# Output product of an attention kernel: from one f32 matmul to three one-pass matmuls of high and low parts, in six of eight units

## What was changed

`project` of units 0 to 5 no longer makes one f32 matmul of 512 columns, but three one-pass matmuls (`F32R`) that add up in the same bank: high weights by high output, low weights by high output, high weights by low output. ScalarE makes the high part of the weights once, in the start, and POOL the low part. In each of the units 2 to 7, ScalarE makes the high part of `oT` between the exponentials of steps 2 and 3, and POOL subtracts it from `oT` to get the low part, right after its sum of step 2. The two parts lie in the space of the low keys of the first pair of heads, which are done by then. The product of unit 6 stays one f32 matmul, and that of unit 7, which has its own form, is untouched. A tile of the feed-forward part (`x2` of the first half), which nothing uses, is dropped to make room.

```diff
+        oT_hi, oT_lo = (k_lo[:, 0, i * BANK:(i + 1) * BANK] for i in range(2))
+        wo_hi, wo_lo = (sb(n, [P, PAIRS, D], F32R) for n in ("wo_hi", "wo_lo"))
...
@@ POOL
-            for i in range(2, 4 + EARLY):
+            for i in range(2, 4):
+                first_low(i)
+            wait(pool, wo_hi_made, 1)
+            G.tensor_tensor(wo_lo[:], wo_sb[:], wo_hi[:].bitcast(F32), ALU.subtract).then_inc(wo_lo_made, 1)
+            for i in range(4, 4 + EARLY):
                 first_low(i)
...
+            def low_output(n):
+                wait(pool, o_hi_made, n + 1)
+                G.tensor_tensor(oT_lo, oT[:], oT_hi.bitcast(F32), ALU.subtract).then_inc(o_lo_made, 1)
+
             for n in range(NU):
                 if n >= 2:
                     normalize(n - 2)
                 for t in range(1, JT if n < LAST else POOL_LAST + 1):
                     sum_step(n, t)
+                    if n >= 2 and t == 2:
+                        low_output(n - 2)
                     if 4 <= n <= 6 and t == 4:
                         residual(n - 4)
@@ ScalarE
+            def high_output(n):
+                wait(act, o_made, n + 1)
+                A.copy(oT_hi, oT[:]).then_inc(o_hi_made, 1)
...
             for j in range(1, IT):
                 v_copy(j)
+            act.wait_ge(wo_landed, 32)
+            A.copy(wo_hi[:], wo_sb[:]).then_inc(wo_hi_made, 1)
             make_high(0)
...
+                    if j == 2 * g and n >= 2 and part == 1:
+                        high_output(n - 2)
                     if j == 2 * g and g in BETWEEN:
                         make_high(BETWEEN[g])
@@ TensorE
             def project(n):
-                wait(pe, o_made, n + 1)
-                T.matmul(ps_misc, wo_sb[:, UNITS[n][0], :], oT[:], start=True, stop=True).then_inc(out_mm, 1)
+                if n == LAST - 1:
+                    wait(pe, o_made, n + 1)
+                    T.matmul(ps_misc, wo_sb[:, UNITS[n][0], :], oT[:], start=True, stop=True).then_inc(out_mm, 1)
+                    return
+                pair = UNITS[n][0]
+                wait(pe, wo_lo_made, 1)
+                wait(pe, o_hi_made, n + 1)
+                T.matmul(ps_misc, wo_hi[:, pair, :], oT_hi, start=True, stop=False)
+                T.matmul(ps_misc, wo_lo[:, pair, :], oT_hi, start=False, stop=False)
+                wait(pe, o_lo_made, n + 1)
+                T.matmul(ps_misc, wo_hi[:, pair, :], oT_lo, start=False, stop=True).then_inc(out_mm, 1)
```

More of the change, by code:

```diff
@@ L222, in __init__ @@
                 if q == 0:
-                    self.yn, self.x2, self.x2b = (take(n, IT, D) for n in ("yn", "x2", "x2b"))
+                    self.yn, self.x2b = (take(n, IT, D) for n in ("yn", "x2b"))
                     self.h2T = take("h2T", BANK)
@@ L266, in build_adaln @@
             "den_mm", "den_copied", "inv_made", "rden_made", "rden_landed", "o_copied", "o_made", "out_mm", "y_added", "dve_own"))
+        wo_hi_made, wo_lo_made, o_hi_made, o_lo_made = (sem(n) for n in ("wo_hi_made", "wo_lo_made", "o_hi_made", "o_lo_made"))
         y_rest_made, shift_mm, y_turned, x2_made, x2b_made, xn2_made, h2_turned, h2_made, fused_mm, fused_read = (sem(n) for n in (
```

## What the kernel has to compute

```python
mod = (silu(c) @ wmod).reshape(6, 1, 128)          # sa, ca, ga, sb, cb, gb; ga and gb pushed away from 0
h = layernorm(x) * (1 + ca) + sa
q, k = heads(h @ W_qk + b_qk)                      # 8 heads of 64
v = h @ W_v + b_v
attn = softmax(q @ k.T * 64 ** -0.5)
o = attn @ v                                       # 1024 x 512, the 8 heads side by side
y = layernorm(o @ W_out + b_out, gamma, beta)      # o @ W_out is the product that is changed
x = x + ga * (y + h) * 2 ** -0.5
h2 = layernorm(x) * (1 + cb) + sb
out = x + gb * (h2 @ W_lin.T + b_lin + top2_of_8_experts_rank4(h2))
```

## Where the time went without the edit

| what | value |
|---|---|
| time before, median of 3 runs | 224.67 us (224.24 to 224.79) |
| profiled execution: its own time, and span of its slowest core | 224.03 us, 222.0 us |
| busy in the span: PE (TensorE), DVE (VectorE), ACT (ScalarE), POOL | 212.3, 155.4, 101.3, 162.6 us |
| share of PE in the chain of work that ended last | 82% |
| mean granted TensorE clock, slowest core | 0.997 of full speed |
| POOL busy in unit 3 (99.5 to 120.5 us) | 17.90 of 21.00 us |
| POOL busy in unit 4 (120.5 to 141.6 us) | 19.27 of 21.10 us |
| POOL busy in unit 5 (141.6 to 162.4 us) | 19.04 of 20.80 us |
| POOL busy in unit 6 (162.4 to 182.9 us) | 19.05 of 20.50 us |

### Profiler output for the unedited kernel

One profiled execution on the slowest core, in us unless ns is written; L12 is line 12 of the kernel. 1 busy time (PEld: TensorE's weight loads), 2 busy tenths in 40 slices (PEclk: granted clock), 3 DMA queues, 4 the chain that ended last, 5 costly groups with the idle time before them and its releaser, 6 DMA issues.

```text
span 221.4 us, 3451 instructions; the slowest of 8 cores (220.5 to 222.0 us)
## 1 busy us (share of the span) xinstructions
PE 212.7 (96%) x1222; PEld 112.9 (51%) x1222; DVE 155.5 (70%) x352; ACT 101.2 (46%) x143; POOL 162.5 (73%) x91
## 2 busy tenths in 40 slices
PE   7999998999999999999999999999999999999992
PEld 3576565555455454555455544454554445447441
DVE  2787977685686577458656978585876497279994
ACT  2575576545653554456335435453453346422210
POOL 4145726699599979886989799889989999990022
PEclk9999999999999999999999999999999999999799
DMA  5730000000001001000100010001001000000002
GB/s 133 193 59 4 0 0 0 0 5 0 0 21 30 0 1 42 9 0 0 43 8 0 12 39 2 0 19 34 0 3 37 13 0 3 0 0 1 0 0 95
DMA packets 6800, 4.46 MB, mean 20 GB/s; under 512 B 2760, under 2 KB 6272, under 8 KB 6784
## 3 DMA queue, kind: packets, MB, share of 16 engines
q1 hardware_dynamic: 6064, 4.12, 7.1%
q10 hardware_dynamic: 720, 0.14, 0.4%
HBM read 2.13 MB, written 0.52 MB: 12 GB/s over the span
## 4 chain that ended last, share of the span: by engine, by line
PE 86%; DVE 9%; issue 2%; ACT 1%; POOL 1%; DVEq 0%; POOLq 0%; ACTq 0%
PE psum L1193 26%; PE psum L1174 20%; PE psum L1146 10%; PE psum L1183 6%; PE psum L1216 3%; PE psum L1282 3%; PE psum L1101 3%; PE psum L1108 2%; PE psum L1205 2%; PE psum L1102 1%; PE psum L1287 1%; DVE mx L820 1%; DVE rightb L793 1%; PE psum L1118 1%; DVE w_stage L872 1%
## 5 line engine op out<-in xcount | busy, mean ns | idle before, releaser
L469 POOL TENSOR_TENSOR prob_sum<-prob_sum,probs 128x1024 f32<-128x1024 f32 x46 | 109.9, 2389 | 18.9 <-ACT probs L571 14.9
L820 DVE TENSOR_REDUCE mx<-psum 128x2 f32<-128x1024 f32 x64 | 78.0, 1224 | 34.8 <-PE psum L1146 34.7
L571 ACT ACTIVATE probs<-psum 128x1024 f32<-128x1024 f32 x64 | 63.0, 1023 | 61.6 <-PE psum L1183 61.5
L1193 PE MATMUL psum<-probs,v 128*64 128x512 f32 x256 | 62.2, 605 | 0.0
L1193 PEld LDWEIGHTS psum<-probs,v 128*64 128x64 f32 x256 | 15.4, 136 | 30.6 <-issue 24.4
L1146 PE MATMUL psum<-k_hi,q_hi 64*128 64x512 f32 x128 | 28.8, 450 | 0.9 <-DVE mx L820 0.6
L1174 PE MATMUL psum<-q_hi,k_hi 64*128 64x512 f32 x128 | 25.9, 400 | 0.0
L1174 PE MATMUL psum<-q_lo,k_hi 64*128 64x512 f32 x128 | 25.3, 391 | 0.0
L1183 PE MATMUL psum<-m_rows,minus 64*128 64x512 f32 x128 | 25.2, 388 | 0.0
L1174 PE MATMUL psum<-q_hi,k_lo 64*128 64x512 f32 x128 | 25.2, 388 | 0.0
L1146 PEld LDWEIGHTS psum<-k_hi,q_hi 64*128 64x128 f32 x128 | 11.9, 183 | 17.9 <-issue 13.6
(11 more groups left out here) (222 smaller groups left out, 248.2 us busy)
## 6 DMA issues: line engine op xcount, KB each, us to landing
rden<-den_inv SPq DMA_DIRECT2D x48, 32.0 KB, 1.9
x_sb<-in_x SPq DMA_DIRECT2D x2, 256.0 KB, 3.9
wmod_sb<-in_wmod SPq DMA_DIRECT2D x1, 256.0 KB, 3.1
w_stage<-in_w_v SPq DMA_DIRECT2D x1, 256.0 KB, 3.5
wo_sb<-in_w_out SPq DMA_DIRECT2D x1, 256.0 KB, 3.7
out<-x2b SPq DMA_DIRECT2D x2, 128.0 KB, 1.8
out<-w_stage SPq DMA_DIRECT2D x2, 128.0 KB, 2.2
m_rows<-mT SPq DMA_DIRECT2D x14, 2.0 KB
```

The source lines that it names most:

```text
L469: G.tensor_tensor(total, so_far, probs[(n * JT + t) % RING][:], ALU.add).then_inc(summed, 1)
L571: A.activation(probs[j % RING][:], scores(j).rearrange("p k n -> p (k n)"), ACT.Exp, scale=SCALE).then_inc(exp_done, 1)
L820: V.tensor_reduce(mx2[:, i % 2, :, i // 2], rows_banks(r), AX, ALU.max).then_inc(rows_max, 1)
L1193: mm = T.matmul(ps_o[head * DH:(head + 1) * DH, :], v[:, t, h * DH:(h + 1) * DH], probs[j % RING][:, head * BANK:(head + 1) * BANK], start ...
```

## Expected

TensorE was taken to bound the attention loop, with POOL next. The matmul saving of -0.95 us and +1.55 us for the wait in unit 6 gave +0.6 us, to 225.3 us, range 224.1 to 226.2.

## Timing with the edit

The edit cost 1.9% of the run time.

The changed kernel takes 229.33 us (median of 4 runs) beside 224.57 us for the kernel before. One of the four took 254.73 us, with four cores at a mean granted clock of 0.82, and the ratios in this document leave such runs out. Here the ratio is 1.0194, 95% interval 1.0155 to 1.0233: slower by 1.9%. The profiled execution took 227.92 us, with a span of 226.0 us where the kernel before had 222.0.

The account below looks back on a forecast made before the run.

Parts of the forecast that it names:

- Three one-pass products take 0.16 us less than the f32 one: Output product of units 0 to 5: 0.90 us instead of 1.06, six times, 0.95 us off TensorE's path.
- the case that POOL's sums stayed early enough: Unit 6: POOL's sums end before TensorE's denominators need them, only the matmul saving is left, 223.8 us; faster had chance 0.15.
- ScalarE's copies fall into idle time: ScalarE's copies, and the work on the weights in the start, were to fall into idle time.
- In units 4 and 5 the subtraction takes up idle time, and the sums end 0.2 us before TensorE asks: Units 4 and 5: POOL's added 1.27 us fills its idle time; sums still end some 0.2 us before TensorE's denominators.
- TensorE waits 1.5 us in unit 6: End of unit 6: POOL's sums end near 182.65, TensorE could begin denominators at 181.1, so it waits about 1.5 us.
- In unit 7 TensorE's delay stays the larger one: Unit 7: POOL's final sum comes 1.3 us later, VectorE's late sum has about 1.2 us slack, so TensorE's delay decides.

Follow-up runs that it names:

- the subtraction alone: Kernel before plus one POOL 128x512 subtraction (oT minus itself, result unused) after the sum of step 2 in units 2 to 7; 228.54 us, ratio 1.0167.

## Review

### Why the prediction was wrong

The forecast was a small loss of 0.6 us, 225.3 us, with a range up to 226.2. The direction was right and the size was not: 229.33 us was measured.

**The main cause.** The change gives POOL a subtraction of 1.29 us per unit, which makes the low part of the output. It moves POOL's sums of the exponentials, and that costs time in two ways. The larger one was not in the forecast at all: a VectorE instruction that reads two inputs from SBUF stood still until POOL's running instruction had ended. With the sums moved, the 128x8 maximum that joins two sets of row maxima took 1.61 us in units 2 to 5, where it had taken 0.54, and 2.30 us in unit 6, where it had taken 0.92. It lies right on the way to the row maxima that TensorE needs. Making that one instruction a one-input reduction took 2.11 us off the 3.07 us that the change costs in the loop (from the first denominators to the last), and nothing off the loop of the kernel before. The smaller way is POOL's own lateness: TensorE waits 1.59 us for the sums of unit 6. With both undone (the reduction, and the last two of the six products made f32 again, so that POOL has no subtraction in units 6 and 7) the kernel is back at the time before (ratio 0.9985, 0.9957 to 1.0014), with the other four three-part products and ScalarE's copies for them still in it.

**"Three one-pass products take 0.16 us less than the f32 one": right as a price, wrong as a gain.** The product takes 0.90 us instead of 1.06. But the six savings were booked as 0.95 us off TensorE's path, and with the subtractions left out (the matmuls and copies kept) the loop shortened by 0.23 us only. Units 2, 3 and 7 gave back 0.16 to 0.18 us each. In units 4 and 5 VectorE's row maxima set the pace for part of the unit: TensorE's wait for them in unit 4 was 0.58 us in the kernel before and 0.77 with the saving. At the end of unit 6 POOL's sums did: in the kernel before the denominators began 0.19 us after POOL's last sum. A saving on the busiest engine reaches the end only as far as the next wait for another engine, and that wait then grows. So the time foretold for the case that POOL's sums stayed early enough, 223.8 us, was out of reach too: with no subtraction at all the kernel took 225.47 us. In the changed kernel even units 2 and 3 gave nothing back (21.69 and 20.49 us, as before): the 0.17 us went into the late maxima.

**"ScalarE's copies fall into idle time": held.** With copies and matmuls in and the subtraction out, the loop is shorter than before, not longer. The work on the weights in the start cost 0.3 us at most: the median core reached its first denominators at 58.2 us beside 57.9, where the cores of one execution lie 1.2 to 1.6 us apart.

**"In units 4 and 5 the subtraction takes up idle time, and the sums end 0.2 us before TensorE asks": this is the step that failed.** In unit 4 of the changed kernel POOL ended its sums at 141.54 us and the denominators began at 142.93, so they were in time. But the units grew by 0.88 and 0.80 us all the same, since VectorE was late, and only that left the sums in time: with the one-input reduction in the changed kernel, TensorE waited 0.64 us for POOL's sums at the end of unit 4 and about 0.2 us at the end of unit 5. The step looked at POOL only as the maker of sums, and not as an engine whose instructions keep others from working. The sign stood already in the kernel before. Its 128x8 maximum took 0.53 us in the loop for 8 numbers per partition, where one in the start, with POOL idle, took 0.17, and in unit 4 it ended when a sum of POOL's did (126.48 + 2.39 = 128.87, 128.36 + 0.53 = 128.89):

```profile
126.48 2.39 POOL L469 TENSOR_TENSOR prob_sum<-prob_sum,probs 128x1024 f32<-128x1024 f32 x1
128.36 0.53 DVE L824 TENSOR_TENSOR mx<-mx 128x8 f32<-128x8 f32 x1
```

The Trainium skill tells of this rule in "SBUF — State Buffer", under "Who interferes with whom": a VectorE instruction with two SBUF inputs contends with a GpSimd instruction that reads SBUF, the one that comes second stands still for the whole of the other, and `tensor_reduce` on trn2 never contends. The runs agree on each point: the two-input max ended with POOL's sum, and the reduction took 0.17 us in the middle of one. By the same page `copy` and `tensor_scalar` can contend as well, in modes that use both ports; the trace agrees, with the 128x40 copy of unit 4 going from 0.35 to 1.28 us and the 128x168 `tensor_scalar` of unit 5 from 1.40 to 2.30.

**"TensorE waits 1.5 us in unit 6": right.** It waited 1.59 us, and the unit grew by 1.36. There was luck in the figure: both engines came to that point more than 2 us later than the forecast had them (POOL at 184.99 us, not 182.65), and only the distance between them came out.

**"In unit 7 TensorE's delay stays the larger one": right in the loop, wrong in the end.** Unit 7 itself kept its length (19.39 us). POOL's three residual instructions run while VectorE makes its late sums, in both kernels, and one engine holds the other up. In the kernel before, VectorE's late sum began first (196.85 us) and took its 1.21 us, while POOL's second residual instruction took 2.23. In the changed kernel POOL's first one began 0.14 us ahead of the late sum, and VectorE waited:

```profile
199.96 1.27 POOL L452 TENSOR_TENSOR res<-xn,bc 128x512 f32<-128x512 f32 x1
200.10 2.20 DVE L885 TENSOR_TENSOR prob_sum<-prob_sum,probs 128x1024 f32<-128x1024 f32 x1
201.30 2.14 POOL L455 TENSOR_TENSOR res<-res,x_sb 128x512 f32<-128x512 f32 x1
202.83 2.85 DVE L885 TENSOR_TENSOR prob_sum<-prob_sum,probs 128x512 f32<-128x512 f32 x2
```

The late sum took 2.20 us, and the next two 2.85 us instead of 2.32. From the last denominators to the end a core needs 21.55 us instead of 20.85. With no subtraction in units 6 and 7 (three-part products in units 0 to 3 only) the undisturbed cores needed 20.8 to 21.0.

**The sum, as it came out.** The loop gives +3.07 us and the end +0.70: 3.8 us. The rest, about 0.9 us, is in the slowest core alone. Over four executions of the changed kernel and thirteen of the kernel before (run beside the first four of the other kernels), the median core takes 225.3 us after and 221.4 before (3.9 us apart), and the slowest core 227.1 and 222.1 (5.0 apart, as medians). In three of the four executions after, one or two cores had a mean granted clock below 0.989 and needed 227.0 us or more, while no other core was over 226.0. Those executions have no trace. In the traces of the other kernels run here cores fall behind their neighbours in three ways:

- The clock drops from 2.4 to 1.2 GHz 2 to 3 us after the last denominators, with TensorE busy for most of the time up to the drop, and comes back 6.8 us later. Such a core makes its last write 1.0 to 1.4 us later than its neighbours (twelve cores).
- The last write of the output takes 1.4 to 1.9 us longer, also in cores whose clock stayed up (five cores).
- The clock drops in the start: one core of the kernel with the subtraction alone was at 1.2 GHz from about 11.6 to 15.0 us, and reached its first denominators at 60.1 us, the others at 57.0 to 58.3.

A shorter drop, of 3.4 us, is in four of the eight cores of the kernel before and in four of the changed one, and their ends are no longer than those of their neighbours. Cores with a mean below 0.989 were 4 of 32 after the change and 8 of 104 before it, 13 of 32 with the subtraction alone, 13 of 32 with three-part products in units 0 to 3 only, and 22 of 32 with the one-input maxima in the changed kernel. What decides whether a core falls behind has not been found, and that part stays open: it moves the slowest core by about 1 us and explains neither the loop nor the median core.

### What to carry to other kernels

Before work is put on POOL, list VectorE's instructions with two inputs in SBUF (and its fp32 copies and `tensor_scalar` from SBUF to SBUF) that lie on the way to the critical engine: each can wait out a whole POOL instruction, here up to 2.3 us for a 128x8 maximum, and moving POOL's work in time alone changes who waits. Idle time on POOL doesn't say that more work there is free: here it cost 0.8 to 0.9 us in units whose POOL had 1.8 us idle. A very small instruction with a long row is the sign; giving it one input (a reduction over a view) cost nothing here (142.66 beside 142.67 us of loop in the kernel before) and took that coupling away. POOL's own work is then the next limit. Count a saving on the critical engine only up to its next wait for another engine, here six savings of 0.16 us that came to 0.23 us in all.

### What the runs showed of the hardware that was not expected

POOL's subtraction of a 128x512 tile from itself takes 1.04 us, and of two different tiles 1.29 us.

The last write of the output took 4.2 to 4.7 us from its start to the end of the core's span in 5 of the 64 cores of the eight profiled executions, and 2.7 to 3.1 us in the others. That alone makes a core the slowest one.

Apart from what hangs on the clock at the end, the loop is very regular: the distance from the first to the last denominators, over 140 us, differs by 0.2 us at most between the 8 cores of an execution. Differences of a tenth of a microsecond per unit can be read from one profile, where the time of the slowest core scatters by about 1 us from run to run.
